# Rounding half of one x tile per group on GpSimd instead of VectorE

### Which function is being tuned?

```python
h1 = jax.nn.relu(jnp.dot(x, W1.T) + b1)     # x (512, 12288), W1 (256, 12288)
h2 = jax.nn.relu(jnp.dot(h1, W2.T) + b2)    # W2 (32, 256)
out = jnp.dot(h2, Wout.T) + bout            # Wout (1, 32)
```

### What was edited?

GpSimd gets a program of its own. For each group it waits until the group has landed and the w_hi of the group before is done, and then copies columns 256 to 511 of the first tile of x into x_r. VectorE copies columns 0 to 255 of that tile. TensorE waits for both before the first tile of each group, and so does the transfer that loads the slot anew.

```diff
+    CUT = NB // 2
...
             def free(r, s):
                 g = (r - 1) * RING + s
                 sp.wait_ge(w_lo_ready, g + 1)
                 sp.wait_ge(x_checked, g + 1)
+                sp.wait_ge(second_half_rounded, g + 1)
...
             def multiply(r, s):
                 for t in range(T):
+                    if t == 0:
+                        pe.wait_ge(second_half_rounded, r * RING + (s + 1))
                     pe.wait_ge(tiles_ready, r * (RING * T) + (s * T + t + 1))
...
-            def round_x(s, t):
-                return nc.vector.tensor_copy(x_r[:, s, t * NB:(t + 1) * NB], raw_x(s, t, 1))
+            def round_x(s, t, columns=NB):
+                return nc.vector.tensor_copy(x_r[:, s, t * NB:t * NB + columns], raw[:, s, t * NB:t * NB + columns])
...
                 dve.wait_ge(landed[s], r * 16 + 16)
-                round_x(s, 0).then_inc(tiles_ready, 1)
+                round_x(s, 0, CUT).then_inc(tiles_ready, 1)
                 round_x(s, 1)
...
+        @block.gpsimd
+        def _(pool):
+            def take(r, s):
+                pool.wait_ge(landed[s], r * 16 + 16)
+                pool.wait_ge(w_hi_ready, r * RING + (s + 1))
+                pool.sem_inc(half_begun, 1)
+                nc.gpsimd.tensor_copy(x_r[:, s, CUT:NB], raw[:, s, CUT:NB]).then_inc(second_half_rounded, 1)
+
+            with pool.Fori(0, rounds) as r:
+                for s in range(RING):
+                    take(r, s)
```

More of the change, by code:

```diff
@@ L78, in bass_three_layer_mlp @@
         tiles_ready = sem("tiles_ready")
+        half_begun = sem("half_begun")
+        second_half_rounded = sem("quarter_rounded")
         w_hi_ready = sem("w_hi_ready")
```

### What does the profiler show before the change?

One profiled execution on the slowest core, in us unless ns is written; L12 is line 12 of the kernel. 1 busy time (PEld: TensorE's weight loads), 2 busy tenths in 40 slices (PEclk: granted clock), 3 DMA queues, 4 the chain that ended last, 5 costly groups with the idle time before them and its releaser, 6 DMA issues.

```text
span 100.6 us, 1570 instructions
## 1 busy us (share of the span) xinstructions
PE 95.9 (95%) x416; PEld 70.8 (70%) x416; DVE 72.5 (72%) x199; ACT 76.7 (76%) x101; POOL 0.2 (0%) x4
## 2 busy tenths in 40 slices
PE   5979999999999999999999999999999999999971
PEld 2327877777787777777777777777777777777830
DVE  1138778877777877887777787778877777778831
ACT  5138888888878887998878887889878887889720
POOL 0000000000000000000000000000000000000000
PEclk9999999999999999999999999999999999999997
DMA  3899999999999999999999999999999999995000
GB/s 88 323 421 425 440 414 429 429 429 410 432 421 429 418 425 418 436 421 410 432 421 429 418 418 425 436 421 410 432 425 425 418 418 425 432 412 207 0 0 7
DMA packets 4905, 37.81 MB, mean 376 GB/s; under 512 B 676, under 2 KB 808, under 8 KB 808
## 3 DMA queue, kind: packets, MB, share of 16 engines
q1 hardware_dynamic: 4904, 37.79, 90.4%
HBM read 37.79 MB, written 0.00 MB: 376 GB/s over the span
## 4 chain that ended last, share of the span: by engine, by line
PE 90%; DMA 5%; DVE 1%; ACT 1%; issue 0%; SPq 0%; ACTq 0%
PE h_ps L178 88%; DMA raw<-xw 5%; PE h_ps L191 1%; ACT h L301 1%; DVE x_r L234 0%; SPq L129 0%; PE y_ps L198 0%; DVE h L267 0%; DVE y L271 0%; ACTq L300 0%
## 5 line engine op out<-in xcount | busy, mean ns | idle before, releaser
L178 PE MATMUL h_ps<-x_r,w_lo 128*128 128x512 f32 x192 | 76.1, 396 | 0.7 <-DVE x_r L234 0.7
L178 PE MATMUL h_ps<-x_r,w_hi 128*128 128x512 f32 x192 | 75.3, 392 | 0.0
L234 DVE CAST x_r<-raw 128x512 fp32r<-128x512 f32 x96 | 37.8, 422 | 16.1 <-DMA raw<-xw 16.1
L178 PEld LDWEIGHTS h_ps<-x_r,w_lo 128*128 128x128 f32 x192 | 36.0, 187 | 16.4 <-DVE x_r L234 4.4
L295 ACT ACTIVATE low_copy<-raw 128x1536 bf16<-128x1536 uint16 x32 | 46.9, 1467 | 0.0
L237 DVE TENSOR_TENSOR w_lo<-raw,w_hi 128x256 fp32r<-128x256 f32 x96 | 37.7, 420 | 4.9 <-ACT w_hi L293 2.8
L293 ACT ACTIVATE w_hi<-raw 128x768 fp32r<-128x768 f32 x32 | 27.2, 849 | 17.7 <-DMA raw<-xw 17.7
L178 PEld LDWEIGHTS h_ps<-x_r,w_hi 128*128 128x128 f32 x192 | 36.1, 188 | 5.5
L295 ACT ACTIVATION_READ_ACCUMULATOR low_copy<-raw (+1 forms) x32 | 6.0, 187 | 0.0
L170 PE MATMUL h_ps<-zeros 128*128 128x512 bf16 x10 | 4.5, 634 | 0.0
L170 PEld LDWEIGHTS h_ps<-zeros 128*128 128x128 bf16 x10 | 1.5, 152 | 2.7 <-issue 2.7
(11 more groups left out here) (13 smaller groups left out, 2.0 us busy)
## 6 DMA issues: line engine op xcount, KB each, us to landing
raw<-xw SPq DMA_DIRECT2D x31, 1152.0 KB, 8.6
raw<-xw SPq DMA_DIRECT2D x1, 1024.0 KB, 8.4
raw_w<-xw SPq DMA_DIRECT2D x1, 128.0 KB, 2.2
held<-consts SPq DMA_DIRECT2D x1, 36.0 KB, 8.2
out<-y SPq DMA_DIRECT2D x1, 2.0 KB
```

The source lines that it names most:

```text
L178: last = nc.tensor.matmul(h1_ps[:, m, :], of_tile(w, s, t, m), x_r[:, s, t * NB:(t + 1) * NB], start=False, stop=False, skip_group_check=True)
L234: return nc.vector.tensor_copy(x_r[:, s, t * NB:(t + 1) * NB], raw_x(s, t, 1))
```

### What were the times without the change?

| | |
|---|---|
| time, median of 3 runs | 102.24 us (102.16 to 102.39) |
| the profiled execution: its time, its span | 102.39 us, 100.6 us |
| TensorE matmul busy | 95.9 us (95%) |
| VectorE busy | 72.5 us (72%) |
| ScalarE busy | 76.7 us (76%) |
| GpSimd busy | 0.2 us |
| DMA queue of the loads | 90.4% of 16 engines' span, 37.79 MB |
| mean granted TensorE clock | 0.994 |

### What was expected?

Loads and TensorE were taken to bound the kernel together. The 102.24 us before plus about 0.4 for TensorE's later start, with next to nothing gained on VectorE, gave 102.65 us, range 102.2 to 103.3.

### What happened to the run time?

The edit cost 0.53% of the run time.

The changed kernel takes 102.88 us (median of 7 runs, 102.73 to 102.97) against 102.24 us before: ratio 1.0053, 95% interval 1.0036 to 1.0070, so 0.37 to 0.72 us slower. The profiled execution took 102.86 us, with a span of 101.1 us.

The account below looks back on a forecast made before the run.

Parts of the forecast that it names:

- the mechanism: TensorE's first tile of a group waits for GpSimd's half, so each group starts 0.25 to 0.6 us later.
- loads and TensorE bound the kernel together: Last groups: landings 2.79 us apart, twelve matmuls take 2.74 us, so TensorE runs on the heels of the loads.
- a late first tile counts once and not per group: Mid-stream lateness shifts TensorE once; a delayed first tile in the last two groups moves the end by as much.
- work taken off VectorE is worth nothing: VectorE's shorter casts buy next to nothing: tile 1 needs ScalarE's w_hi, 0.85 us after landing; casts were done by 0.77.
- the saving as 0.19 us a group: On VectorE, the change takes some 0.19 us of the 0.38 us cast off each group.
- GpSimd's copy was put at 0.45 us: Estimated length of GpSimd's half copy: 0.19 us at VectorE's pace, 0.76 at a quarter of it, 0.45 taken.
- the wait for VectorE: GpSimd's copy may have to wait for VectorE's casts: ready about 0.7 us after landing behind one, 1.0 behind both.
- two branches: GpSimd's half ready about 0.7 us after landing if it waits for VectorE's half cast, 1.0 if also the second.
- The second branch: GpSimd waits for VectorE's second cast as well, so its half of the first tile is ready 1.0 us after landing.
- The strongest way to no change: GpSimd's copy starts with VectorE's, done by 0.4 us; tile 0 no later, time 102.2 us; within 0.2% had chance 0.25.

### Why was the prediction right?

The forecast was 102.65 us, 102.2 to 103.3, slower with a chance of 0.7; measured were 102.88 us, 0.64 more than before. The direction and the mechanism held; the delay was put at 0.4 us and was 0.55 by the trace.

The main cause: TensorE cannot start a group before GpSimd's half of its first tile is there, and GpSimd has it ready 0.89 us after the landing (0.208 until it begins, 0.681 for the copy; the landing is taken as VectorE's start on the group), where VectorE alone had the whole tile rounded in 0.43. In the group before the last the first matmul begins 1.08 us after the landing instead of 0.59, 24 matmuls follow without a gap, and the last of them begins 6.39 instead of 5.84 us after it. That is 0.55 us, within the interval of the measured loss, 0.37 to 0.72.

About half of the delay, 0.27 us, is GpSimd waiting for VectorE. Its copy and VectorE's cast of tile 1, which begins in the same moment, take turns. With that cast held back until GpSimd was done, the copy took 0.404 us instead of 0.675, and the last matmul came 0.33 us earlier. In a kernel with GpSimd's copies in the last four groups only, GpSimd began 0.05 us before VectorE's cast, and it was VectorE that waited: the copy took 0.40 us and the cast 0.63 instead of 0.42. The Trainium skill, page "SBUF — State Buffer", section "Who interferes with whom", says that a cast of VectorE that uses both its ports and a GpSimd instruction exclude each other for a whole instruction, and that the one issued first goes. By that rule, the 0.675 against 0.404 us and the 0.63 against 0.42 us agree: the copy ended 0.26 us behind the cast that it waited for, the cast 0.28 us behind the copy, within 0.01 us in every group. That VectorE's cast uses both its ports no run here shows, and the delays of 0.27 and 0.21 us are less than the whole length of the other instruction (0.42 and 0.40 us).

Point by point:

- That loads and TensorE bound the kernel together, so that a late first tile counts once and not per group, was right. Loads stayed 2.79 us apart and on time (90.19 against 90.27 us) with 32 copies on GpSimd. With GpSimd copying in groups 4 to 19 only, the last groups were back at 0.61 and 5.84 us after the landing, although one load was late there and that kernel's time was no better (102.86 us). It is the group before the last alone that sets the end: in the last group GpSimd's half was ready 0.53 us before TensorE came to it.
- That work taken off VectorE is worth nothing was right: its two casts ended 0.14 us earlier, and its idle time in front of w_lo, which needs ScalarE's w_hi, rose from 4.9 to 9.2 us in all. The prediction took the saving as 0.19 us a group; a cast of half the columns takes 295 ns against 422, so it was 0.13.
- GpSimd's copy was put at 0.45 us; with VectorE's cast of tile 1 held back it takes 0.40. That it came so near is luck as much as reasoning: the 0.45 was chosen between 0.19 and 0.76 without a row that has GpSimd at such a copy.
- The term that was sized too low is the wait for VectorE. The prediction gave two branches, tile ready at 0.7 us if GpSimd waits for one cast, at 1.0 if for both, and set the sum between them at 0.4. The second branch is the one that happened: the copy is over only after VectorE's second cast, at 0.89 us. It came 0.11 us sooner than that branch had it, since only 0.26 us of the copy lie behind the cast and not all of it. TensorE's first matmul is 0.49 us later, its last 0.55. Of the 0.55, the last 0.06 us came behind the first matmul: the next two starts are 0.27 and 0.24 us on instead of 0.23 (91.27, 91.54, 91.78).
- The strongest way to no change, a copy that begins with VectorE's and is done by 0.4 us, did not come: GpSimd begins 0.2 us after VectorE, and even 64 columns are done only 0.49 us after the landing.
- The low clock, 3.4 us near the start of one execution, which the forecast had not seen, costs nothing that could be measured: with it and without it the changed kernel took 102.86 and 102.85 us. TensorE works the lag off before the last groups, as its 12 matmuls take 2.74 us and a load 2.79.

What stays open is how much of the 0.64 us the wait for VectorE is in measured time: with it taken away the kernel took 102.60 us where the kernel before took 102.35 on the same chip. These 0.25 us fit the 0.22 us that its trace has left at the last matmul, but the interval of that ratio (0.9995 to 1.0052) reaches from nothing to the whole loss. The 0.33 us are the trace's. That the order of the two is what decides is seen in two kernels that differ in their loops as well; a kernel that only begins GpSimd's copy a little earlier, in all 32 groups, has not been measured.

### What carries over to other kernels?

Sharing a tile between two engines helps only if the slower share is ready sooner than the whole was on one engine: add the second engine's start (here 0.2 us) and its own pace (0.40 us for half of what VectorE does whole in 0.43), and look at what VectorE does in the very next moment. Before taking work off an engine, see what it waits for after that work; here it was ScalarE, so that the time saved became waiting. When two executions differ in the middle of the stream, measure from the last landings to the end: two executions of the changed kernel agree there to 0.01 us (1.08 and 1.09, 6.39 and 6.38), while the medians of the variants were too scattered to be told apart.

### What did the runs show of the hardware?

- GpSimd's copy and VectorE's cast delay one another, and the second ends a fixed time behind the first. Begun within 0.01 us of each other, the cast took 0.42 us and the copy 0.675 instead of 0.40, and ended 0.26 us after the cast. With GpSimd 0.05 us ahead the copy stayed at 0.40 us and the cast grew to 0.63, and ended 0.28 us after the copy; with GpSimd 0.1 us ahead on a copy of 64 columns the cast grew to 0.46 and ended 0.28 us after it.
- GpSimd begins its copy 0.21 to 0.22 us after VectorE begins on the same landing: in the chain 0.22 us lie between its first step behind the landing (6.60) and the copy (6.82), with two steps of its queue in them. With one step in place of the two it was 0.16 us.
- A cast from 128x256 costs VectorE 295 ns, one from 128x512 422 ns: halving the columns saves less than a third.
- A packet of instructions of 8 KB fetched in mid-stream came with one packet of a load that took 0.99 us instead of some 0.35, and that group landed 0.49 us late.
- After 2.04 us without a matmul TensorE was granted 1.2 GHz for 3.4 us in one execution; after 1.28 us in another it kept 2.4 GHz.
